# Four piece buffers, loaded a whole pair of rows ahead, for the splitting of expert weights

## The edit

There are four piece buffers (`SPLITS` is 4), and four semaphores for their loads, in place of two. In the search for the maxima piece k is loaded when piece k - 4 has been taken (k - 2 before). In the splitting, the load that follows the store of piece q is that of piece q of the next pair, into the buffer that has just been read. The split buffers (`w_split`) stay two, and ScalarE's high part now waits for a store in the first pair's pieces 2 and 3 and in all of later pairs, as before.

```diff
-        w_piece = [sb(f"w_piece{k}", [P, MAX_COLS]) for k in range(2)]
+        w_piece = [sb(f"w_piece{q}", [P, MAX_COLS]) for q in range(SPLITS)]
...
-        piece_in = [sem(f"piece_in{k}") for k in range(2)]
+        piece_in = [sem(f"piece_in{q}") for q in range(SPLITS)]
...
             def load_max_piece(k):
                 half, at = divmod(k * MAX_COLS, W_COLS)
-                sp.dma_start(w_piece[k % 2][:, :], weights_of(half)[:, at:at + MAX_COLS]).then_inc(piece_in[k % 2], 16)
+                sp.dma_start(w_piece[k % SPLITS][:, :], weights_of(half)[:, at:at + MAX_COLS]).then_inc(piece_in[k % SPLITS], 16)
 
             def load_split_piece(i, q):
-                sp.dma_start(w_piece[q % 2][:, 0:SPLIT_COLS], weights_of(q % 2)[:, split_cols(i, q)]).then_inc(piece_in[q % 2], 16)
+                sp.dma_start(w_piece[q][:, 0:SPLIT_COLS], weights_of(q % 2)[:, split_cols(i, q)]).then_inc(piece_in[q], 16)
...
-            load_max_piece(0)
-            load_max_piece(1)
+            for k in range(SPLITS):
+                load_max_piece(k)
...
                         sp.dma_start(w_parts[q % 2][:, :, cols], w_split[q % 2][:, :, :]).then_inc(split_stored[q % 2], 16)
-                        if q < 2:
-                            load_split_piece(i, q + 2)
-                        elif not last:
-                            load_split_piece(i + 1, q - 2)
+                        if not last:
+                            load_split_piece(i + 1, q)
...
                         sp.wait_ge(max_taken, k + 1)
-                        if k + 2 < MAX_PIECES:
-                            load_max_piece(k + 2)
+                        if k + SPLITS < MAX_PIECES:
+                            load_max_piece(k + SPLITS)
                         else:
-                            load_split_piece(SPLIT_FROM, k % 2)
+                            load_split_piece(SPLIT_FROM, k % SPLITS)
...
-                if not (isinstance(i, int) and q < 2):
+                if not (isinstance(i, int) and i == SPLIT_FROM and q < 2):
                     act.wait_ge(split_stored[k], 16 * now)
-                act.wait_ge(piece_in[k], 16 * (MAX_PIECES // 2) + 16 * now + 16)
-                act.activation(w_split[k][:, HIGH, :], w_piece[k][:, 0:SPLIT_COLS], ACT.Copy, scale=scale[:, k:k + 1]
+                act.wait_ge(piece_in[q], 16 * (MAX_PIECES // SPLITS) + (16 * (i - SPLIT_FROM) + 16))
+                act.activation(w_split[k][:, HIGH, :], w_piece[q][:, 0:SPLIT_COLS], ACT.Copy, scale=scale[:, k:k + 1]
                                ).then_inc(w_high_ready[q], 1)
...
-                    dve.wait_ge(piece_in[k % 2], 16 * (k // 2) + 16)
-                    greatest(piece_max[:, k:k + 1], w_piece[k % 2][:, :]).then_inc(max_taken, 1)
+                    dve.wait_ge(piece_in[k % SPLITS], 16 * (k // SPLITS) + 16)
+                    greatest(piece_max[:, k:k + 1], w_piece[k % SPLITS][:, :]).then_inc(max_taken, 1)
...
-                dve.scalar_tensor_tensor(out=w_split[k][:, LOW, :], in0=w_piece[k][:, 0:SPLIT_COLS], scalar=scale[:, k:k + 1],
+                dve.scalar_tensor_tensor(out=w_split[k][:, LOW, :], in0=w_piece[q][:, 0:SPLIT_COLS], scalar=scale[:, k:k + 1],
                                          in1=w_split[k][:, HIGH, :], op0=ALU.mult, op1=ALU.subtract).then_inc(w_low_ready[q], 1)
```

## What the kernel has to compute

```python
def reference(x, ctx, mask, ...):
    # self attention: q and k normalized per head, softmax(4 * q k^T)
    x = layernorm(x + self_attention(x, ...))
    x = layernorm(x + cross_attention(x, ctx, ctx, mask, ...))

    def ffn(x):
        probs = softmax(x @ gate_w.T)
        top_w, sel = top_k(probs, 2)
        combine = one_hot_sum(sel, top_w / sum(top_w))
        h = gelu(einsum('th,ehf->tef', x, W1) + b1)
        y = einsum('tef,efh->teh', h, W2) + b2
        out = einsum('teh,te->th', y, combine)
        return out + gelu(x @ sW1 + sb1) @ sW2 + sb2
    return layernorm(x + ffn(x))
```

## The kernel as it stood

| | before |
|---|---|
| median of 3 runs | 1368.98 us (1366.56 to 1370.37) |
| profiled execution, its own time | 1367.95 us |
| span of the profile | 1366.2 us |
| TensorE (PE) busy | 1178.0 us, 86% |
| VectorE (DVE) busy | 956.7 us, 70% |
| ScalarE (ACT) busy | 675.2 us, 49% |
| GpSimd (POOL) busy | 464.2 us, 34% |
| mean granted clock of TensorE | 0.959 |
| chain that ended last | PE 48%, issue 18%, DVE 10%, POOL 9%, DMA 7% (6% of it w_piece<-W) |

### One profiled run, no edit

How to read it: one execution, slowest core, us unless ns; L and a number is a source line. 1 busy time by engine, 2 the same in 40 slices (tenths; PEclk the granted TensorE clock), 3 DMA queues, 4 the chain that set the end, 5 groups by cost and what they waited for, 6 DMA issues and landing times.

```text
span 1366.2 us, 32669 instructions
## 1 busy us (share of the span) xinstructions
PE 1178.0 (86%) x11092; PEld 966.4 (71%) x11093; DVE 956.7 (70%) x2101; ACT 675.2 (49%) x1578; POOL 464.2 (34%) x432
## 2 busy tenths in 40 slices
PE   4587788999999999998759989999999999989860
PEld 2466666777767777676548978899999999877640
DVE  3899777888887888877477655666666666545766
ACT  1254566676666666676433434444444444443322
POOL 4334354445544554444017720211111112111222
PEclk9899999999999999999979999999999999999985
DMA  5566334433444334431358941111111111102447
GB/s 193 161 190 171 96 94 132 135 105 104 132 135 135 110 119 133 138 115 52 121 178 299 319 145 44 47 48 46 46 48 49 49 44 47 44 26 70 134 140 229
DMA packets 99480, 157.86 MB, mean 116 GB/s; under 512 B 9421, under 2 KB 78798, under 8 KB 99152
## 3 DMA queue, kind: packets, MB, share of 16 engines
q1 hardware_dynamic: 88528, 123.27, 29.3%
q10 hardware_dynamic: 4352, 16.78, 3.8%
q0 software_dynamic: 6528, 16.86, 3.4%
HBM read 99.05 MB, written 58.86 MB: 116 GB/s over the span
## 4 chain that ended last, share of the span: by engine, by line
PE 48%; issue 18%; DVE 10%; POOL 9%; DMA 7%; ACT 3%; POOLq 2%; DVEq 2%; SPq 1%; ACTq 0%
PE up_psum L1682 18%; PE down_psum L1689 18%; DMA w_piece<-W 6%; POOL qk_rn L721 5%; PE ps_self L1493 2%; PE ps_scores L1522 2%; PE ps_scores L1605 2%; PE ps_cross L1502 2%; PE ps_cross L1493 2%; PE xT_psum L1662 2%; DVE piece_max L1152 1%; PE ps_self L1487 1%; POOL rstd L714 1%; DVE qk L1041 1%; POOLq L814 1%
## 5 line engine op out<-in xcount | busy, mean ns | idle before, releaser
L949 ACT ACTIVATE hid<-up_psum,b_now,unscale 128x256 f32<-128x256 f32 (+1 forms) x448 | 219.9, 546 | 351.9 <-PE up_psum L1682 318.5
L1682 PE MATMUL up_psum<-xsT,w_all 128*128 128x256 f16 (+1 forms) x1920 | 241.3, 264 | 10.4 <-issue 8.9
L1689 PE MATMUL down_psum<-w_all,hid_parts 128*128 x1728 | 237.8, 274 | 0.1
L1682 PEld LDWEIGHTS up_psum<-xsT,w_all 128*128 x1920 | 177.4, 99 | 31.6 <-issue 12.1
L803 POOL DMA_INDIRECT y_dram<-ys,row_of x72 | 72.3, 1005 | 373.2 <-DVE ys L1420 366.0
L1219 DVE TENSOR_SCALAR hid_parts<-hid,scale 128x512 f16<-128x512 f32 x208 | 103.2, 496 | 125.2 <-ACT hid L949 124.9
L1689 PEld LDWEIGHTS down_psum<-w_all,hid_parts 128*128 128x128 f16 x1728 | 167.7, 98 | 20.9 <-issue 0.3
L721 POOL TENSOR_TENSOR qk_rn<-qk_ss,minus_half 128x32 f32<-128x32 f32 x32 | 175.6, 5488 | 14.7 <-DVE qk_ss L1069 14.7
L714 POOL TENSOR_TENSOR rstd<-mv,minus_half 128x1 f32<-128x1 f32 x96 | 57.5, 599 | 337.6 <-DVE mv L1017 337.5
L1221 DVE SCALAR_TENSOR_TENSOR hid_parts<-hid,scale,hid_parts 128x512 f16<-128x512 f32 x208 | 158.6, 763 | 15.7
L1689 PE MATMUL down_psum<-w_sh,hid_parts 128*128 128x256 f16 x768 | 113.1, 289 | 27.5 <-DVE hid_parts L1221 13.8
(11 more groups left out here) (209 smaller groups left out, 1980.1 us busy)
## 6 DMA issues: line engine op xcount, KB each, us to landing
w_piece<-W SPq DMA_DIRECT2D x36, 512.0 KB, 3.9
w_piece<-W SPq DMA_DIRECT2D x48, 384.0 KB, 3.8
w_parts<-w_split SPq DMA_DIRECT2D x48, 384.0 KB, 3.1
w_all<-w_parts ACTq DMA_DIRECT2D x16, 1024.0 KB, 8.6
xs_dram<-empty SPq DMA_DIRECT2D x12, 774.0 KB, 5.3
xs<-xs_dram SPq DMA_DIRECT2D x36, 258.0 KB, 2.7
y_in<-y_dram SPq DMA_DIRECT2D x16, 512.0 KB, 6.3
x_in<-x SPq DMA_DIRECT2D x32, 128.0 KB, 2.1
```

Of the source, the lines that this page charges most:

```text
L949: a = act.activation(hid[b % 2][:, at, rows], up_psum[:, b, at * ROWS_OF:(at + 1) * ROWS_OF][:, rows], ACT.Gelu, bias=b1_now[par][:, t, m: ...
L1682: t = pe.matmul(up_psum[:, b, at + h * n:at + (h + 1) * n], w1_of(one, a, c, m), xsT[par][:, x, c, h * n:(h + 1) * n], start=(k == 0), sto ...
L1689: d = pe.matmul(down_psum[t][:, 0:DIM], hid_parts[par][:, h, m, t * P:(t + 1) * P], w2_of(e[t] if isinstance(e, list) else e, a, m), start ...
```

## Measured

Faster: a run takes 1.0% less time than it did.

| | before | after |
|---|---|---|
| median of the runs | 1367.77 us (1366.34 to 1370.37) | 1354.35 us (1353.53 to 1355.94) |
| ratio | | 0.9895, 95% interval 0.9872 to 0.9919 |
| span of the profile | 1366.2 us | 1351.8 us |
| busy PE, DVE, ACT | 1178.0, 956.7, 675.2 us | 1178.2, 956.2, 676.1 us |

A forecast was written before the change was run, and what follows sets the result against it. The prediction put the bound on the chain of waits through a late expert-piece load in attention. 14 us over 12 pairs plus 1 to 2 us in the search, about 15 us off 1369, gave 1354 us (1343 to 1364).

The forecast's parts named there:

- The main cause: Attention stage: a late expert-piece load holds ScalarE's split 3.29 us, delaying copy x2T; TensorE waits 1.41 us for it.
- Not the whole wait comes back: Splitting: of the 3.29 us, 1.2 us per pair returns, at most 1.6, over 12 pairs: 14 us.
- The 0.8 us wait of the other half: Splitting, other half of a pair: ScalarE's 0.82 us wait is covered by x2T's 0.75 us on TensorE; counted as nothing.
- The long wait: Splitting: ScalarE's 3.29 us wait for a late load, ascribed to piece 0; piece 2 was given the 0.82 us wait.
- One to two us from the search for the maxima: Search for the maxima: VectorE waits 3.5 us for loads on the chain; 1 to 2 us counted as gain.
- The warning that GpSimd may cap the gain: Attention rows: GpSimd runs 17.5 us of a row without an outside wait, which may cap the gain.
- The danger seen: ScalarE waits for stores landing as late as 7.0 us; early loads delay first rows 3 to 5 us: 1374 us.

## Afterwards

### Why the prediction was right, and which of its terms were off

**The main cause.** The kernel went from 1367.8 to 1354.4 us (ratio 0.9895, 0.9872 to 0.9919; forecast 1354) because ScalarE no longer waits for a late load ahead of a copy that TensorE needs. Before, ScalarE's split of one piece in each pair of rows waited 3.3 us for its load, and the copy x2T stood behind it in ScalarE's order; x2T came 6.87 us after the copy o2T, and 5.23 us in the other half of the pair, where the wait before it was 0.8 us and TensorE held x2T in any case. TensorE's next product and VectorE's copy of the logits waited in turn: VectorE 13.4 us for that product before, 1.6 us after. The proof is the kernel before with the same two buffers and the load as late as before (issued 0.24 us after o2T, landed 5.4 us later, against 0.25 and 5.7 us), in which ScalarE makes x2T and the copy behind it (o1T) ahead of that split: 1355.6 us (ratio 0.9897, 0.9849 to 0.9945), with pairs of 37.23 us, exactly those of the change. What cost time was what stood behind the late load in ScalarE's order, not that the load was late. Which of the two copies mattered was not tried.

The Trainium skill says in "TensorE: Matmul & The Clock Gate", in the first table, "Engine queue depth", that the queues of ScalarE, VectorE and GpSimd are strictly first in, first out. The trace agrees: x2T began at 389.38 us, when the split behind the late load had its share of ScalarE (388.54, 0.94 us), and with the split moved behind it x2T began as soon as TensorE allowed, 5.23 us after o2T.

**The time itself was hit more closely than the gain.** The forecast was 15 us off a median of 1369 us, so 1354 us; with one more run the median of the kernel before became 1367.8 us, and the gain is 13.4 us. That the forecast lies 0.4 us from the measured 1354.4 us is in part luck.

**Not the whole wait comes back: right, with a size that was off both ways.** Of 3.29 us in a pair, 1.2 us was forecast, 1.6 at most, because x2T is then held by TensorE and the split by the store of its buffer. After the change the split waited 2.0 us for that store, and x2T came 5.57 us after o2T, 0.34 us later than TensorE allowed; the half took 18.62 us all the same, so this much delay cost nothing. The steady pair went from 38.25 us in the mean to 37.23 us, so 1.0 us; the term was a little too large there, as it was read from one pair, of 38.42 us, and the nine in the mean took 0.2 us less. In the first two pairs of the splitting it was too small: they took 39.8 and 40.7 us before and 38.1 and 38.4 after, 4.0 us for the two. There the late load landed 7.3 and 6.6 us after its issue, and 5.3 to 5.8 us in the later pairs. The two misses nearly cancel, which is luck: 14 us forecast, 13.1 us measured between the first and the last pair.

**The 0.8 us wait of the other half counts as nothing: borne out.** x2T was held by TensorE there before (0.75 us) and after (1.67 us), 5.23 us after o2T both times, and that half took 18.61 us with the wait and 18.62 us without.

**Which load was late, and why.** The long wait was put down to piece 0 and the short one to piece 2; by the order of the pieces in the program it is the other way round. The forecast does not change, as both were read by their times. But the mix-up hides what the late load has in front of it: once a pair SyncE issues a 774 KB store of cleared rows, then the store of piece 0, then the load of piece 2, within 1.2 us. That load landed after 5.3 to 7.3 us in every pair, the other 36 after 3.2 to 4.1 us. After the change the store of piece 0, in the same place, took 4.4 to 6.4 us where the others took 2.7 to 3.4 us, and became ScalarE's new wait. That the 774 KB store is the reason is not shown, as no run moved it; it would have been a smaller change than two more buffers.

**One to two us from the search for the maxima: not resolved.** The profile has the splitting's first pair 1.07 us earlier. But with four buffers in the search alone the kernel took 1368.2 us against 1372.2 us (ratio 0.9982, 0.9959 to 1.0005), and with four in the splitting alone 1358.6 us (ratio 0.9900, 0.9869 to 0.9932). The split of the gain is clear; its small part isn't told from zero. VectorE's last maximum started at 147.3 us in the profile of the kernel before, at 146.3 us in that of the reordered kernel and at 149.6 us in that with four buffers in the splitting alone, all three with two buffers for the search, so 1 us and more is what such a place moves by itself.

**The warning that GpSimd may cap the gain: wrong reading.** GpSimd was read as working 17.5 us of a row without an outside wait, because the chain of waits calls 3.0 us and 5.7 us of it "issue". The view of waits puts such gaps down to VectorE's mv (213.9 us in 57 waits, the longest 5.7 us, before the change): GpSimd was idle. With half of GpSimd's power operation taken out, its work fell from 18.0 to 13.8 us a pair and the pair from 37.23 to 37.20 us in the mean. An "issue" piece in a chain is to be checked against the waits of that engine before it is called work.

**The danger seen (stores in place of loads, and early loads that delay the first rows by 3 to 5 us): not borne out.** ScalarE did wait for stores instead, 24.3 us in 12 waits, but in the steady pairs this delayed x2T too little to cost anything. With two more split buffers, so that this wait is gone, all pairs took 37.23 us; only the first two, 38.1 and 38.4 us, got shorter, by 2.0 us together. The early loads left no delay of 3 to 5 us: VectorE's work on the mask (bias_parts) began at 35.0 us after the change and at 34.1 us before it, and in the other kernels at 32.0 to 34.8 us with four early loads and at 33.8 and 34.4 us with two.

**What sets 37.23 us a pair stays open.** It is neither the late load nor the wait for the store of the parts: with the load late but behind x2T, with the load a pair ahead, and with the wait for the store gone as well, the pair took 37.23 us. Half of GpSimd's power operation taken out gave 0.03 us a pair in the mean, but a wait of VectorE for another result of GpSimd of the same length, 0.5 us, took the place of the one that went away. VectorE is busy 31.0 of the 37.2 us and its waits are short ones (0.8 us at most in the pair looked at) for TensorE and GpSimd; TensorE is busy 34.9 us; the loop through these was not taken apart.

### What to carry to other kernels

When an engine waits for a late transfer, look at what stands behind the wait in that engine's order: here 3.3 us of waiting cost 1.0 us a pair, and moving one stage behind a needed copy gave the same time as two more buffers and earlier loads. The ceiling of the gain could be read from the same trace, from the other half of the pair, in which the wait ahead of the copy was too short to hold it (5.23 us from copy to copy in place of 6.87). Look also at what stands ahead of the late transfer in the queue of the engine that issues it: here a store of 774 KB. When a wait is replaced by another of nearly its length (2.0 us for the store), ask whether the next instruction is still held by someone else before calling it the new bound.

### What the runs showed of the hardware beyond that

Rows outside the splitting move by some us from run to run with TensorE's granted clock. One row of the batch, from one start of GpSimd's power operation (qk_rn) to the next, at 149 us, of the kernel after and of the kernel before with x2T moved ahead (stretch, length, busy PE, PEld, DVE, ACT, POOL with instructions, granted clock, DMA share, GB/s):

```profile
149.39:171.70 22.31, 17.20 (x178) 13.53 (x178) 15.94 (x47) 13.06 (x33) 9.39 (x9) 1.00 0.15 36
```

```profile
149.38:174.35 24.97, 19.84 (x178) 15.28 (x178) 15.95 (x47) 12.35 (x32) 9.38 (x8) 0.86 0.16 35
```

The same 178 matmuls took 17.20 us at a granted clock of 1.00 and 19.84 us at 0.86, a mean of stretches at 2.4 and at 1.2 GHz, and the row 2.7 us more. In what TensorE had to do the two do not differ. With four buffers in the search alone this row took 25.1 us, again at 0.86. That is as much as the search could gain or lose, and why a single pair of profiles does not price it; the pair of the splitting, at 1.00 and 37.23 us again and again, does.

A load of 384 KB landed 3.0 us after its issue at the least and 3.6 us in the median in the kernel after. The Trainium skill, "DMA: Bandwidth & Descriptors", section "Anatomy of one DMA — SWDGE (gpsimd) path", fits another way of issuing with 2.0 us plus bytes over 436 GB/s, by which this would be an estimated 2.9 us; the loads here are issued by SyncE; their shortest agrees, and their median lies 0.7 us above it. Eleven of them, issued behind a store of 774 KB and one of 384 KB, took 5.2 to 6.6 us.
